# Idle bfloat16 products between the units of batch 0's preparation in the attention stage

## What was changed

TensorE gets products of the bfloat16 identity with itself, 512 columns wide, into banks 2 and 3, which nothing reads. They stand behind every unit of batch 0's preparation from the fourth on: one behind a "max" unit, two behind any other. Ahead of the first, TensorE waits until the layernorm's means have been read out of these banks. The units themselves and their order stay.

```diff
+        def idle_products(pe, bank, n):
+            for _ in range(n):
+                pe.matmul(ps[:, bank, :], ident16[:, :], ident16[:, :].unsqueeze(1).to_broadcast([P, TPB, P]),
+                          start=True, stop=True, skip_group_check=True)
...
-            for j in range(STEPS):
-                side_step(0, j)
+            for n in range(USES):
+                side(0, n)
+                if n == 3:
+                    pe.wait_ge(S["ln_xc"], 4 * c["ln"] + NB)
+                if n >= 3:
+                    idle_products(pe, 2 + n % 2, 1 if SIDE_USES[n][0] == "max" else 2)
             side_step(1, 0)
```

## The computation

```python
h = _layernorm(x, ln1_w, ln1_b); h = depthwise_conv3(h)        # causal
q, k, v = jnp.split(h @ attn_w, 3, axis=-1)                    # 16 heads of 8
q = q * cos + _rotate_half(q) * sin
k = k * cos + _rotate_half(k) * sin
scores = jnp.einsum('bqhd,bkhd->bhqk', q, k) / sqrt(8)
scores = jnp.where(causal, scores, -1e30)
p = jax.nn.softmax(scores, axis=-1)
x = x + jnp.einsum('bhqk,bkhd->bqhd', p, v).reshape(B, T, C) @ proj_w
```

## Baseline

| | |
|---|---|
| median of 3 runs | 2001.83 us (1997.03 to 2002.90) |
| profiled execution | 2002.2 us, span 2000.4 us |
| mean granted clock of TensorE | 0.939 |
| busy: PE, DVE, ACT, POOL | 87%, 75%, 66%, 32% |
| L1381 matmul of the maxima (all batches, both stages) | x512, 137.5 us busy, 54.6 us idle before |
| L1762 reduction of the maxima | x352, 216.4 us busy, 60.3 us idle before |

### Its profile

One profiled execution on the slowest core, in us unless ns is written; L12 is line 12 of the kernel. 1 busy time (PEld: TensorE's weight loads), 2 busy tenths in 40 slices (PEclk: granted clock), 3 DMA queues, 4 the chain that ended last, 5 costly groups with the idle time before them and its releaser, 6 DMA issues. The chain is left out here.

```text
span 2000.4 us, 24599 instructions
## 1 busy us (share of the span) xinstructions
PE 1744.4 (87%) x8743; PEld 1103.4 (55%) x8743; DVE 1491.3 (75%) x2453; ACT 1316.4 (66%) x2110; POOL 632.6 (32%) x761
## 2 busy tenths in 40 slices
PE   8999788889888979999677887999787678888998
PEld 5888565657565656888323333787232333333786
DVE  6887677877787766878876773687788777773787
ACT  6999586667767778999545666555653445666554
POOL 1444210111101111444525433132698425423131
PEclk9999999999999998999878988999899879998999
DMA  3222000000000001221000000110355000000210
GB/s 104 76 69 66 19 19 1 19 19 19 1 19 19 11 11 49 74 79 48 17 1 1 1 1 1 59 58 0 113 163 176 1 1 1 1 1 1 68 49 21
DMA packets 35081, 73.12 MB, mean 37 GB/s; under 512 B 3600, under 2 KB 8080, under 8 KB 34960
## 3 DMA queue, kind: packets, MB, share of 16 engines
q1 hardware_dynamic: 34960, 71.56, 11.1%
HBM read 70.03 MB, written 1.51 MB: 36 GB/s over the span
## 5 line engine op out<-in xcount | busy, mean ns | idle before, releaser
L673 DVE TENSOR_TENSOR hid_lo<-arena,hid_hi 128x512 fp32r<-128x512 f32 x384 | 343.2, 906 | 71.5 <-ACT arena L619 70.0
L1762 DVE TENSOR_REDUCE arena<-ps 128x1 f32<-128x512 f32 (+3 forms) x352 | 216.4, 640 | 60.3 <-PE ps L1385 54.5
L1553 ACT ACTIVATE arena<-ps 128x1024 f32<-128x1024 f32 (+3 forms) x256 | 167.9, 702 | 106.7 <-PE ps L1400 106.0
L557 PE MATMUL ps<-x_hi,w_hi 128*128 128x512 f32 x512 | 209.1, 408 | 1.9 <-DVE arena L788 1.9
L558 PE MATMUL ps<-x_lo,w_hi 128*128 128x512 f32 x512 | 203.7, 398 | 0.0
L559 PE MATMUL ps<-x_hi,w_lo 128*128 128x512 f32 x512 | 203.7, 398 | 0.0
L616 ACT ACTIVATE hid_hi<-ps,wslot 128x512 fp32r<-128x512 f32 x256 | 177.1, 692 | 34.2 <-PE ps L559 6.4
L1381 PE MATMUL ps<-arena 128*128 128x512 bf16 (+3 forms) x512 | 137.5, 330 | 54.6 <-DVE arena L1762 23.1
L1668 POOL TENSOR_SCALAR_AFFINE_SELECT arena<-arena 128x256 f32<-128x256 f32 x256 | 109.8, 435 | 228.9 <-ACT arena L1553 225.9
L619 ACT ACTIVATE arena<-ps,wslot 128x512 f32<-128x512 f32 x256 | 175.1, 684 | 0.0
L640 POOL TENSOR_TENSOR x<-x,arena 128x512 f32<-128x512 f32 x64 | 108.2, 1694 | 147.3 <-DVE arena L631 147.3
(11 more groups left out here) (333 smaller groups left out, 4146.2 us busy)
## 6 DMA issues: line engine op xcount, KB each, us to landing
arena<-gates_dram SPq DMA_DIRECT2D x96, 256.0 KB, 3.4
arena<-bc_dram SPq DMA_DIRECT2D x79, 256.0 KB, 3.4
wslot<-pack_a SPq DMA_DIRECT2D x16, 514.5 KB, 3.4
wslot<-pack_b SPq DMA_DIRECT2D x8, 900.5 KB, 4.5
wslot<-pack_c SPq DMA_DIRECT2D x8, 768.0 KB, 4.2
res<-x_in SPq DMA_DIRECT2D x4, 256.0 KB, 4.9
out_dram<-res SPq DMA_DIRECT2D x4, 256.0 KB, 2.9
con<-consts_dram SPq DMA_DIRECT2D x1, 575.0 KB, 3.9
```

Source lines behind the costliest of these rows:

```text
L557: pe.matmul(ps[:, bank, :], w1, hi, start=start, stop=False)
L673: dve.tensor_tensor(hid_lo[item % 2][:, k, :], hid32[:, k, :], hid_hi[item % 2][:, k, :].bitcast(F32), ALU.subtract).then_inc(S["hid_ok"], 1)
L1553: act.activation(pt[:, u % NPT, :, 0:n], ps[:, 2 * r:2 * r + 2, 0:n], ACT.Exp, scale=SCALE).then_inc(S["exp_ok"], 1)
L1762: dve.tensor_reduce(neg_max[:, i, heads[0]:heads[-1] + 1:step], ps[:, bank, 0:len(heads) * keys].rearrange("p (m k) -> p m k", k=keys), AX ...
```

## Timing with the edit

The kernel needs nearly the same time, 0.43% less.

The changed kernel took 1997.05 us, the median of 22 runs (1989.07 to 2004.42), against 2003.16 us for the kernel before in 22 runs of its own (1995.53 to 2022.34). The ratio is 0.9957, 95% interval 0.9941 to 0.9973: faster by 0.43%, or 8.6 us (5.4 to 11.8). The ratio and its interval are taken over all runs of both kernels; the two medians alone differ by 6.1 us, which lies within that interval. 1997.05 us lies in the range of 1994.5 to 2005.5, and the outcome held likeliest, the same time within 2%, came about; but the fall is clear of the noise and larger than the 1.5 us that were forecast.

What follows compares the result with a forecast made beforehand. In batch 0's preparation no engine was held saturated: TensorE, partly at clock 0.50, and the engines emptying its banks wait in turn. Gains of 7.5 us less costs of 6 us net 1.5 us: 2000.3 us, range 1994.5 to 2005.5.

Steps and rivals of the forecast that it cites:

- The gain in the widest maxima: Last row maxima of batch 0's preparation: with the clock held, six or seven pairs save 0.21 us each, 1.3 us.
- The gain behind them: After the widest maxima: next query, key and value products save about 1.1 us, transposes and first scores about 1 us.
- The total of the gains: Batch 0's preparation in both attention stages: 3.5 us a stage, a little more in the second, 7.5 us in all.
- The cost at the hand-overs: Key/query hand-overs: TensorE's waits absorb only part of two products, costing 0.4 to 0.6 us at each of four.
- The cost behind the last unit: Behind the preparation's last unit in each stage: the added products cost 0.4 us.
- The cost in the first maxima: First row maxima of each stage: they already fill the low-clock TensorE, so added products cost 0.5 to 1 us.
- The strongest way to the slow side: Opening: clock stays low, products cost 0.45 us each on the path, late gain small, 2006 us; chance of slower 0.12.

## Looking back

### Why the prediction was right about the gain and wrong about the cost

**Main cause.** The time fell by 8.6 us (0.43%) because the 512-column products that nobody reads keep TensorE at its full clock in most of the preparation of batch 0 (60 short units of TensorE a stage: products, transposes and row maxima for four blocks of 128 tokens). From the first key transposes to the first value product the two attention stages took 54.95 and 56.86 us before and 51.69 and 52.22 us after, 7.9 us less together, with the mean granted clock going from 0.78 and 0.68 to 0.93 and 0.92. With the same 140 products only 16 columns wide the stretches took 55.33 and 57.00 us at 0.75 and 0.68, and the kernel 0.9997 of the time before (0.9973 to 1.0021).

**The gain in the widest maxima (the last row maxima, over 512 columns): right, undersized.** I said that a pair of VectorE's reductions would lose its wait of 0.21 us for TensorE, 1.3 us a stage. The reductions now run twelve in a row in 7.45 us, 0.62 us each where a pair came every 1.50 us. From the second transpose of block 3 to that of block 4 this gave 1.84 and 2.30 us. In the second stage the clock had been low earlier too, in the maxima of block 3, and the part ahead fell by another 0.99 us, from 22.07 to 21.08.

**The gain behind them: right, about half the size.** The next query, key and value products and the first scores were to bring 2.1 us a stage. From the last unit of the preparation (the second transpose of block 4) to the first value product it was 10.04 us before in both stages, and 9.33 and 9.34 after; with products behind the maxima alone, and so none behind that unit, it was 8.95 in both. So the clock brought 1.09 us and the pair of products took 0.38 of it back. The products' row alone gave what was said, 2.96 us becoming 1.76; the 1 us added for transposes and scores had no row behind it and did not come, as TensorE waits there for ScalarE (2.02 us after, 0.49 before). The clock is low again in that part (eight transposes took 1.01 us where they had just taken 0.61), but that is not what sets its length: the 8.95 us came out alike at a mean clock of 0.94 and of 1.00.

**The total of the gains** was put at 7.5 us. The two named measured 5.1 us (1.84, 2.30 and 0.99) and 2.2 us, 7.3 together: close, but by luck in part, since one was too small and the other too large.

**The cost at the hand-overs: this step failed.** I counted 0.4 to 0.6 us at each of four changes between key and query units, because waits of TensorE of 0.26 and 1.40 us seemed to absorb only part of two products. That reading took the wait ahead of one instruction for all the slack of the chain. The copies of ScalarE and VectorE (1.02 and 0.68 us each) hold the two banks there. At full clock both before and after, the part from block 2's first maxima to block 3's second transpose in the first stage took 21.02 us before and 21.07 after, with 26 single products and five pairs added; without the five pairs it took 21.02 in both stages. With four products at each hand-over the stretches grew by 3.57 and 4.17 us, so the room is limited. That the copies are what gives it is argued from the timelines and not tested by itself.

**The cost behind the last unit: right.** I said 0.4 us; two products cost 0.38 (9.33 us against 8.95 with none), and four cost 0.80 (9.75).

**The cost in the first maxima: this step failed too; its mechanism was right, its condition was not met.** I expected 0.5 to 1 us lost there because those maxima fill TensorE at the low clock. That happens if the products stand behind the maxima alone: 8.17 and 9.05 us instead of 7.38 and 7.79, 0.8 and 1.3 us lost. But the change also puts two products behind the first key unit and two behind the first query unit, which run while the maxima can't start yet. With them the clock was up (0.92 in 976 to 980 us, 0.50 before), and the same part took 6.63 and 6.98 us. A cost of up to 1 us became a gain of 0.8 in each stage.

**The sum.** 7.5 us less 6 us gave 1.5. Of the 6 us only some 0.8 were there, behind the two last units, and the first maxima gave 1.6 instead of taking 1 to 2: the stretches lost 7.9 us, and 8.6 was measured for the kernel (5.4 to 11.8 by the interval). That the time still fell into the range is partly luck. The forecast started from 2001.83 us, the median of 3 runs; the same kernel's median in 22 runs was 2003.16, and 8.6 us less than 2001.83 is 1993.2, just below the range. The strongest way to the slow side, a clock that stays low at the opening, did not come about. The spans of the two profiled executions differ by 13.1 us; 5.4 us of that lie between the two stages, in a stretch that took 526 to 538 us from one profiled execution to another, whatever was changed.

### What to carry to other kernels

Where two engines hand banks back and forth, TensorE's clock can drop although no single wait is long; products that nobody reads, put where TensorE waits anyway, buy it back, and a narrow version of them shows whether the clock is the reason. Leave them out where the next engine's chain starts from the instruction behind them. Price them by the slack of the whole hand-over chain, not by the idle time ahead of one instruction, and test the size: two per hand-over were hidden within the preparation here (21.07 us against 21.02), two behind its last unit cost 0.38 us, and four at each place cost more than the change had gained in the first stage. Put some ahead of the first stretch that fills TensorE, since at the low clock the same product takes twice as long (0.85 us a pair against 0.44) and lies on the path.

### What the runs showed of the hardware that was not expected

In the first stage before, the clock fell to 0.50 in 1008 to 1016 us although from 993 us on no idle time of TensorE in the timeline had been over 0.74 us. The Trainium skill, "TensorE: Matmul & The Clock Gate", section "A second HAM failure mode: psum-queue depth-cycling", describes a kernel that cycles through PSUM banks and whose short idles make the clock swing between its two levels; by that rule a kernel like this one swings too, and the trace agrees: 1.00 in 1000 to 1004 us and 0.50 in 1012 to 1016, with VectorE and TensorE waiting about 0.2 us for each other in every pair.

The low clock also moves between parts of one kernel: with the 16-column products it had risen again within the widest maxima of the first stage (0.50 in 1012 to 1014 us, 0.68 in 1014 to 1016, 1.00 in 1016 to 1018), and there seven reductions ran without a gap in 4.39 us from 1014.92, where in the kernel before the pairs still waited 0.21 us up to 1017. So the waits go with the low clock and not with the added instructions. Why the clock rose there is open.
